# Laying a step's scores over the partitions with a TensorE product of ones in the last layer of a graph network

## The edit

TensorE lays a step's 128 scores over the partitions: the product of a row of 128 ones and the row of scores, contracted over one partition, goes to the same three places in PSUM. It lays them three steps ahead; before it overwrites a place it waits for `scores_ready` of the step that used it. `Y` holds the scores on its first partition only, so the load from `p_dram` is one row of 12544 numbers, no broadcast. ScalarE's `lay_p` and its waits ahead of the walk go, and TensorE gets the waits for the loaded scores and the cleared padding.

```diff
--- before.py
+++ after.py
@@ -589,6 +589,27 @@
                                   start=j == 0, stop=j == J - 1)
                     last.then_inc(S["steps_done"], 1)
 
+                def lay_p(k, buf, ready=None):
+
+                    c = pe.value_load(chunk_at[0:1, 1, ds(k, 1)], min_val=0, max_val=CHUNKS - 1)
+                    b = (k - c).with_bounds(min_val=0, max_val=ACC_BLOCKS - 1)
+                    if ready is not None:
+                        pe.wait_ge(S["scores_ready"], ready)
+                    mm(ps[:, P_BANK + buf, 0:P], ones[0:1, :], Y[0:1, ds(b * P, P)]).then_inc(S["p_laid"], 1)
+
+                if q == GAT:
+                    for k in range(3):
+                        lay_p(k, k)
+                    lay_p(3, 0, ready=1)
+                    step(0, 0)
+                    with pe.Fori(0, (STEPS - 4) // 3) as i:
+                        for n in (1, 2, 3):
+                            lay_p(3 * i + (n + 3), n % 3, ready=3 * i + (n + 1))
+                            step(3 * i + n, n % 3)
+                    for k in range(STEPS - 3, STEPS):
+                        step(k, k % 3)
+                    return
+
                 step(0, 0)
                 written = WRITTEN_FROM[q] if between else STEPS
                 if written > 1:
@@ -766,6 +787,8 @@
             pe.wait_ge(S["src_tabled"], 1)
             path_sum(S["src_tables_mm"])
             pe.wait_ge(S["src_tabled"], 2)
+            pe.wait_ge(S["p_loaded"], 16)
+            pe.wait_ge(S["y_padded"], 1)
             walk(GAT)
 
 
@@ -1001,7 +1024,7 @@
             act.dma_start(p_dram.rearrange("(b p) -> b p", p=P), lot_a.rearrange("p b f -> p (b f)")[0:BLOCKS, 0:P]
                           ).then_inc(S["p_out"], 16)
             act.wait_ge(S["p_out"], 16)
-            act.dma_start(Y[:, 0:NODES], p_dram.partition_broadcast(P)).then_inc(S["p_loaded"], 16)
+            act.dma_start(Y[0:1, 0:NODES], p_dram.rearrange("(o n) -> o n", o=1)).then_inc(S["p_loaded"], 16)
 
 
             def weigh(k, n):
@@ -1012,29 +1035,14 @@
                     last = nc.scalar.mul(at, at, score[:, n % 3, j:j + 1])
                 last.then_inc(S["weights_ready"], 1)
 
-            def lay_p(k, n):
-
-                c = act.value_load(chunk_at[0:1, 1, ds(k, 1)], min_val=0, max_val=CHUNKS - 1)
-                b = (k - c).with_bounds(min_val=0, max_val=ACC_BLOCKS - 1)
-                nc.scalar.copy(ps[:, P_BANK + n % 3, 0:P], Y[:, ds(b * P, P)]).then_inc(S["p_laid"], 1)
-
-            act.wait_ge(S["src_tabled"], 2)
-            act.wait_ge(S["p_loaded"], 16)
-            act.wait_ge(S["y_padded"], 1)
-            for k in range(2):
-                lay_p(k, k)
             weigh(0, 0)
-            lay_p(2, 2)
             with act.Fori(0, BLOCKS // 2 - 1) as i:
                 chain.enter(i, 6)
                 for n in range(1, 7):
                     weigh(6 * i + n, n)
-                    lay_p(6 * i + (n + 2), n + 2)
                 chain.leave(BLOCKS // 2 - 1)
             for k in range(STEPS - 6, STEPS):
                 weigh(k, k)
-                if k < STEPS - 2:
-                    lay_p(k + 2, k + 2)
 
             def exp_lot(m, n):
                 act.wait_ge(S["h_ready"], m + 1)
```

## The program it belongs to

```python
# x: (12500, 128) float32; src, dst: (200000,), dst sorted
def _L3_gnn_ref(h, edge_index, W, a):
    n = h.shape[0]
    row, col = (edge_index[0], edge_index[1])
    Wh = h @ W
    a_src, a_dst = (a[0, :F_OUT], a[0, F_OUT:])
    score = Wh[row] @ a_src + Wh[col] @ a_dst
    edge_e = jnp.exp(-jax.nn.leaky_relu(score, negative_slope=ALPHA))
    e_rowsum = jax.ops.segment_sum(edge_e, row, num_segments=n)
    h_prime = jax.ops.segment_sum(edge_e[:, None] * Wh[col], row, num_segments=n)
    h_prime = h_prime / e_rowsum[:, None]
    return jax.nn.elu(h_prime)

edge_index = jnp.stack([src, dst])
x = _layernorm(x + _L3_gnn_ref(x, edge_index, L3_gnn_W, L3_gnn_a), axis=-1)
```

## Where the time went without the edit

| | before |
|---|---|
| time, median of 3 (lowest to highest) | 10438.07 us (10437.44 to 10439.24) |
| the profiled execution: time, span | 10435.81 us, 10434.0 us |
| mean granted TensorE clock, share of full speed | 0.668 |
| busy in the span: PE, DVE, ACT, POOL | 4947.7, 4078.6, 1648.5, 7579.6 us |
| last layer's gathers (L471, `wh_rows`): count, busy, mean of one | 1568, 1481.0 us, 945 ns |
| first and last of them start at | 8313.8 us, 10296.1 us |
| last layer's step matmuls (L562): count, busy | 4720, 949.6 us |
| ScalarE's copies of scores (L1019): count, busy, mean of one | 295, 74.9 us, 254 ns |
| a product of a row of ones with one row of 128 (L562, `sage_bias`, first two layers), mean of one | 359 ns |
| one register load from `chunk_at`: VectorE, ScalarE, TensorE (median) | 304, 278, 302 ns |

### Profiler output for the unedited kernel

The page is one execution under the profiler, slowest core; times in us unless marked ns, Lnnn a source line. Parts: engine busy times, 40 slices in busy tenths (PEclk is TensorE's granted clock), DMA queues, the critical chain, the costliest instruction groups (busy, mean ns, idle before and its releaser), DMA issues. The chain is left out here.

```text
span 10434.0 us, 118292 instructions
## 1 busy us (share of the span) xinstructions
PE 4947.7 (47%) x25243; PEld 4584.6 (44%) x25244; DVE 4078.6 (39%) x6298; ACT 1648.5 (16%) x4570; POOL 7579.6 (73%) x7979
## 2 busy tenths in 40 slices
PE   4455466544445664444455543333333144444442
PEld 4444455544445554444444443333333144444442
DVE  4555522322222443222223322222222666666666
ACT  0111111000000110000000211111111144444443
POOL 7777777777777777777777547777777467777776
PEclk7676677766666776666677755565666666676666
DMA  4222222222222222222222135555555332222222
GB/s 95 53 54 54 58 62 64 56 53 53 53 53 56 63 64 52 53 53 53 53 54 54 42 94 132 132 132 132 132 133 126 82 52 54 54 54 54 54 54 50
DMA packets 814746, 736.19 MB, mean 71 GB/s; under 512 B 384195, under 2 KB 661626, under 8 KB 814106
## 3 DMA queue, kind: packets, MB, share of 16 engines
q0 software_dynamic: 254016, 522.34, 20.7%
q1 hardware_dynamic: 492336, 167.80, 7.0%
q10 hardware_dynamic: 68176, 43.12, 1.3%
HBM read 595.62 MB, written 137.01 MB: 70 GB/s over the span
## 5 line engine op out<-in xcount | busy, mean ns | idle before, releaser
L562 PE MATMUL ps<-ring,onehot 128*128 x18880 | 3664.0, 375 | 3846.0 <-SPq L335 2738.6
L562 PEld LDWEIGHTS ps<-ring,onehot 128*128 128x128 f32 x18880 | 3450.9, 283 | 4042.9 <-issue 4042.7
L471 POOL DMA_INDIRECT ring<-z_rows,idx_ring x1568 | 1479.8, 944 | 661.1 <-issue 477.7
L471 POOL DMA_INDIRECT ring<-wh_rows,idx_ring x1568 | 1481.0, 945 | 597.1 <-issue 473.5
L471 POOL DMA_INDIRECT ring<-h_rows,idx_ring x1568 | 1479.9, 944 | 495.9 <-issue 477.5
L471 POOL DMA_INDIRECT ring<-x_rows,idx_ring x1568 | 1479.9, 944 | 495.3 <-issue 477.5
L471 POOL DMA_INDIRECT ring<-in_x,idx_ring x1568 | 1486.1, 948 | 478.8 <-issue 475.9
L1103 DVE SCALAR_TENSOR_TENSOR onehot<-key,first_node,ps 128x1024 f32<-128x1024 f32 x1180 | 1508.5, 1279 | 729.1 <-issue 702.7
L1115 DVE TENSOR_TENSOR acc<-acc,ps 128x129 f32 x1180 | 337.4, 286 | 3218.6 <-PE ps L562 3208.7
L1508 DVE TENSOR_TENSOR_SCAN work<-onehot,work,ps 128x1024 f32<-128x1024 bf16 x195 | 457.7, 2347 | 1455.2 <-PE ps L565 1455.2
L565 PE MATMUL ps<-ident,ring 128*128 128x128 f32 x1568 | 385.9, 428 | 1208.8 <-SPq L335 1208.8
(11 more groups left out here) (182 smaller groups left out, 3179.1 us busy)
## 6 DMA issues: line engine op xcount, KB each, us to landing
max_rows<-ring SPq DMA_DIRECT2D x392, 256.0 KB, 4.0
onehot<-starts_dram SPq DMA_DIRECT2D x196, 256.0 KB, 3.7
ring<-in_x,idx_ring POOLq DMA_INDIRECT x1568
ring<-h_rows,idx_ring POOLq DMA_INDIRECT x1568
ring<-x_rows,idx_ring POOLq DMA_INDIRECT x1568
ring<-z_rows,idx_ring POOLq DMA_INDIRECT x1568
ring<-wh_rows,idx_ring POOLq DMA_INDIRECT x1568
idx_ring<-in_src SPq DMA_DIRECT2D x784, 4.0 KB
```

Of the source, the lines that this page charges most:

```text
L471: pool.indirect_dma_start(ring[:, r * J + j, 0:cols], None, table[q], bass.IndirectOffsetOnAxis(idx_ring[:, r, j:j + 1], 0)).then_inc(gath ...
L562: return nc.tensor.matmul(o, lhsT, rhs, start=start, stop=stop)
```

## Expected

GpSimd's issue of gathers was taken to pace the last layer, with only 28.7 us of waits winnable. Sorted words landing earlier shorten the 23.2 us wait: 10438 - 14 = 10424 us, range 10414 to 10438.

## Timing with the edit

New time over old: 0.9983, so close to no change.

The change took the kernel from 10437.46 us (10432.34 to 10440.94, 20 runs) to 10420.01 us (10415.97 to 10422.88, 20 runs): a ratio of 0.9983 with a 95% interval of 0.9977 to 0.9989, so 17 us or 0.17% faster. The profiled execution has a span of 10416.6 us (10434.0 before).

A forecast was written before the change was run, and what follows sets the result against it.

The forecast's parts named there:

- GpSimd's issue sets the pace: Last layer's walk from its first gather: 0.944 us plus 0.30 us per gather, 1568 times, some 1956 us.
- its waits for TensorE's steps: Last layer: GpSimd waits 28.7 us between gathers, 23.2 us of it once before chunk 4; only this can be won.
- The 1956 us given for the gathers: Last layer's walk: forecast total for GpSimd's issue of 1568 gathers at 0.944 us plus 0.30 us each.
- the broadcast holds them up: Before the first step: the 6272 KB broadcast took 20.4 us while the sorted words were on their way, needing 37.3 us.
- The size of it: Before chunk 4: sorted words at 22 to 26 us, 11 to 15 us earlier; wait and end shrink by that.
- its highest chance: Whole kernel: a time within 0.2% of the kernel before, chance 0.81.
- The price of the product: Last layer, TensorE: 295 one-row products; a step may reach 3.80 + 0.36 + 0.30 x 2 plus some waits.
- the gap behind a step: Last layer, TensorE in the low clock: a gap of 1.09 us behind a step's matmuls of 3.80 us.
- The strongest way to the other side: Last layer: TensorE, waiting for scores, falls behind GpSimd; about 10440 us, or 10460 us if worse; chance of slower 0.07.

## Looking back

### Why the prediction was right

The main cause of the 17 us is the score load, not the engine that lays the scores out. A broadcast of 6272 KB became one row of 49 KB, and the load of the sorted edges (784 KB, the sorted words) that ran beside it landed after 20.1 us in place of 37.3 us. With TensorE's product kept and only the broadcast put back, the time was that of the kernel before (ratio 0.9999, 0.9990 to 1.0008); with ScalarE's copies kept and only the load cut to one row, a kernel that weighs with wrong scores on 127 partitions but runs the same instructions, the whole gain was there (ratio 0.9982, 0.9973 to 0.9991).

**What bounds the last layer.** The prediction said that from its first gather on GpSimd's issue sets the pace, 1.25 us for each of 1568 gathers, and that only its waits for TensorE's steps, 28.7 us, could be won. That held. The wait fell to 9.7 us, and the stretch from the first gather to the last fell by 16.7 us. Of the 28.7 us, 23.2 us were one wait, before chunk 4: the ring holds four chunks, and GpSimd can fill its first place again only when the first steps are done. (The 1956 us given for the gathers is a slip: the trace has 1481.0 + 473.5 = 1954.5 us. Nothing hangs on it.)

**Where the gain comes from.** It said that everything up to the first step hangs on the sorted words, and that the broadcast holds them up. That held in kind. The ratio follows the time of the words: 37 us gives 1.000, 28 us gives 0.9991, 20 us gives 0.9983. The words are issued by SyncE and the broadcast by ScalarE, and yet one delays the other. The Trainium skill says why in "DMA: Bandwidth & Descriptors", section "Issuing engines are not separate DMA queues": loads started by different engines run on the same 16 DMA engines and interleave there. By that rule the words go faster once the broadcast is gone, whichever engine issued it; these traces agree, with 37.3 and 20.1 us.

**The size of it.** The prediction put the words at 22 to 26 us without the broadcast, from a store of the gather indices with three quarters as many pieces that took 19.7 us, and so 14 us for the whole. They took 20.1 us, and the gain was 17 us. The saving was put too small by 2 to 6 us: by the piece the store would make 19.7 / 0.75 = 26.3 us, and the load took 20.1 us. The gathers beside it are not the reason, as the load ran beside them too, and the store took 20.3 us after the change. Why a piece costs less on the way in than on the way out is not shown. The time, 10420 us, lay within the stated range of 10414 to 10438 us. Its 0.17% lay within the 0.2% to which the prediction gave its highest chance, though the interval of the measured ratio reaches 0.23%.

**The price of the product.** It counted 0.36 us for one on TensorE. In the profile it is 0.65 us on average (191.3 us busy for 295 products) and 0.79 us where the granted clock is 0.50, that is 1.2 GHz (the low clock). The row that the price came from gives the mean of one matmul, and it counts 392 of them for 196 products: each product shows as two matmuls that overlap, 107.8 us busy or 0.55 us for one product. It also took 1.09 us as the gap behind a step, where the trace gives the idle time before it; the gap behind that step is 1.07 us. Neither mattered: in the low clock a step's matmuls and its product take 3.81 + 0.79 = 4.60 us, VectorE starts steps 4.87 us apart, and the gathers leave 6.6 us for each.

**The strongest way to the other side.** TensorE, waiting for each step's scores before it lays the next ones, might have fallen behind GpSimd. It doesn't. With every product made twice, GpSimd's wait for TensorE was 9.7 us, as with one, and the ratio 0.9983 (0.9974 to 0.9992).

**What the prediction's picture lacked.** It named the broadcast by its bytes alone; no number of the forecast hung on that, as the whole of it went. With the scores broadcast to partitions 0 to 63, half the bytes, nothing was gained (ratio 1.0002, words awaited for 37.7 us). With the same bytes over all partitions or over every second one the words took 28.3 and 27.9 us, and the ratio was 0.9991 in both. Their intervals, 0.9982 to 1.0000, just reach 1, so it is the traces that show the half gain: 13.9 and 13.3 us of wait before chunk 4, between 23.2 us before and 5.8 us after. The words came late by about the time that the packets of the score load took on each DMA engine: 17.2 us late for 16.0 us with the full broadcast, 7.8 us late for 8.6 us with every second partition. With partitions 0 to 63 VectorE waited 18.6 us longer than after the change, for 16.6 us.

What stays open is whether the remaining wait of 5.8 us before chunk 4 can be had. On VectorE the clearing of the accumulator, 10.8 us, stands between the tables and the first step. Moving it was not tried.

### What to carry to other kernels

Where an engine paces a stretch without a gap, look for its few long waits and ask what the first of them hangs on; here one wait of 23 us at the start of a 1982 us walk held most of the 29 us that could be won. Look at what else the DMA engines carry while the load at the head of that chain is under way, whoever issues it: a large broadcast that nobody awaits yet can delay a small load that everybody awaits. Cutting the broadcast to a row was worth 17 us with either engine laying the scores out, so try the two parts of such a change one by one before the credit goes to the engine that looks new.

### What the runs showed of the hardware beyond that

A broadcast to the lower half of the partitions is no cheaper than one to all: 3136 KB to partitions 0 to 63 landed after 22.2 us, with 16.6 us of packet time for each of the 16 DMA engines, and 6272 KB to all 128 took 20.4 us and 16.0 us. The same 3136 KB to the 64 even partitions took 13.3 us and 8.6 us. For one piece of 49 KB that is 4.2 us of packet time in the lower half, 2.0 us over all partitions and 2.2 us in the even ones. The Trainium skill has a map for this in "SBUF — State Buffer", section "Door 1: The DMA port swizzle": the bit for 64 in a partition's number picks one of two ports of a cluster, so partitions 0 to 63 reach 8 of 16 ports, and the even ones of all 128 reach all 16. By that rule half the bytes through half the ports take as long as all through all, and half through all half as long. The traces agree with it on both counts: 16.6 for 16.0 us, and 8.6 us.

A kernel with the scores as one row still needed 20.1 us for 784 KB of sorted words, 40 GB/s, where 6272 KB of broadcast in 49 KB pieces took 20.4 us beside it. The words come in pieces of 32 bytes (eight edges of 4 bytes for each partition and chunk). That the size of the pieces makes them slow is argued from this, and no run changed it.
